# Seeding a scatter-add buffer with the residual divided by the gate

### What is the reference?

```python
ga = (2 * (ga >= 0) - 1) * jnp.maximum(jnp.abs(ga), 0.25)
gb = (2 * (gb >= 0) - 1) * jnp.maximum(jnp.abs(gb), 0.25)
h = _layernorm(x, axis=-1) * (1 + ca) + sa
x = x + ga * attention(h)
h = _layernorm(x, axis=-1) * (1 + cb) + sb
x = x + gb * experts(h)      # sum over 4 experts, each times its share
```

### What was edited?

The first of the two sums is no longer zeroed but for its last 128 rows: attention stores x1 divided by the second gate there. The reciprocal of the gate is made once, put behind the other rows of `mod_rows`, and loaded for each pair into `ke`. GpSimd makes the quotient behind each addition of x1, VectorE for the last pair. `x1_dram`, its load, and the third operation of the end are gone. The normalisation in place of x1 waits for the quotient rather than for the store.

```diff
-ZEROINGS = SUMS * -(-(TOK + P) // P * HID // STAGE)
+ZEROINGS = 1 + -(-(TOK + P) // P * HID // STAGE)
...
+        gate_inverse = ke[:].rearrange("p (b n) -> p b n", n=HID)
...
             def store_x1(j):
-                sp.wait_ge(s["x1_made"], j * PC + PC)
-                sp.dma_start(x1_dram[j * PT:(j + 1) * PT, :].rearrange("(c p) n -> p c n", p=P), x_res).then_inc(s["x1_out"], 16)
+                sp.wait_ge(s["xg_made"], j * PC + PC)
+                sp.dma_start(ys_dram[0][j * PT:(j + 1) * PT, :].rearrange("(c p) n -> p c n", p=P), acc_of(j)).then_inc(s["x1_out"], 16)
+
+            def load_inverse(j):
+                if j:
+                    sp.wait_ge(s["xg_made"], j * PC)
+                sp.wait_ge(s["sk_f"], PC * min(j + 2, PAIRS))
+                sp.dma_start(gate_inverse, of_batches(j, 4 * HID, 5 * HID)).then_inc(s["rg_in"], 16)
...
-            for n in range(SUMS):
-                sums = ys_dram[n].rearrange("(p r) n -> p (r n)", p=P)
-                for first in range(0, (TOK + P) // P * HID, STAGE):
...
+            sp.dma_start(ys_dram[0][TOK:TOK + P, :], wst[:, 1, 0:HID]).then_inc(s["zeroed"], 16)
+            sums = ys_dram[1].rearrange("(p r) n -> p (r n)", p=P)
+            for first in range(0, (TOK + P) // P * HID, STAGE):
...
-                sp.dma_start(x1_sb[:, i:i + 2, :], x1_dram.rearrange("(p i) n -> p i n", i=CH)[:, i:i + 2, :]).then_inc(s[f"back{i}"], 16)
...
             def K(j, c):
+                if c == 0 and j >= 2:
+                    act.wait_ge(s["xg_made"], (j - 1) * PC)
...
             def ln2_rows(j, first):
-                act.wait_ge(s["x1_out"], j * 16 + 16)
+                act.wait_ge(s["xg_made"], j * PC + PC)
...
+            def last_xg(j):
+
+                dve.wait_ge(s["rg_in"], j * 16 + 16)
+                for c in range(PC):
+                    dve.wait_ge(s["x1_made"], j * PC + c + 1)
+                    dve.tensor_tensor(acc_of(j)[:, c, :], x_res[:, c, :], gate_inverse[:, c // 2, :], ALU.mult).then_inc(s["xg_made"], 1)
...
             ln2_spread(j)
+            last_xg(j)
             full_counted()
...
                 dve.tensor_tensor(o, y_all[:, 0, i:i + 2, :], y_all[:, 1, i:i + 2, :], ALU.add).then_inc(s["o_sum"], 1)
                 dve.wait_ge(s["o_sum"], n + 1)
-                dve.tensor_tensor(o, o, gb_sb[:].unsqueeze(1).broadcast_to([P, 2, HID]), ALU.mult).then_inc(s["o_gated"], 1)
-                dve.wait_ge(s["o_gated"], n + 1)
-                dve.tensor_tensor(o, o, x1_sb[:, i:i + 2, :], ALU.add).then_inc(s["o_made"], 1)
+                dve.tensor_tensor(o, o, gb_sb[:].unsqueeze(1).broadcast_to([P, 2, HID]), ALU.mult).then_inc(s["o_made"], 1)
...
                 pool.tensor_tensor(x, acc_of(j)[:, c, :], x, ALU.add).then_inc(s["x1_made"], 1)
+                if c == 0:
+                    pool.wait_ge(s["rg_in"], j * 16 + 16)
+                pool.wait_ge(s["x1_made"], j * PC + (c + 1))
+                pool.tensor_tensor(acc_of(j)[:, c, :], x, gate_inverse[:, c // 2, :], ALU.mult).then_inc(s["xg_made"], 1)
```

More of the change, by code:

```diff
@@ L100, in adaln_block @@
 def adaln_block(nc, x_in, wqT, wkvT, woT, bqT, bkv, routerT, ebias, w_gu, w_down, cT, wmod, consts, out):
-    mod_rows = nc.dram_tensor("mod_rows", (B, 4 * HID), F32).ap()
-    x1_dram = nc.dram_tensor("x1_dram", (TOK, HID), F32).ap()
+    mod_rows = nc.dram_tensor("mod_rows", (B, 5 * HID), F32).ap()
     xs_dram = nc.dram_tensor("xs_dram", (SLOTS + P, ROW), F32).ap()
@@ L225, in adaln_block @@
             sb = lambda name, shape, dt=F32: combine.enter_context(nc.sbuf_tensor(name, shape, dt))
-            x1_sb = sb("x1_sb", [P, CH, HID])
             gb_sb = sb("gb_sb", [P, HID])
@@ L231, in adaln_block @@
         s = {n: ctx.enter_context(nc.semaphore(n)) for n in (
-            "x_ln1_in", "x_res_in", "ident_in", "bias_in", "router_in", "c_in", "mod_in0", "mod_in1", "wkv_in", "wst_in0", "wst_in1", "ga_in", "rows_in", "filled", "zero_made", "zeroed", "final_step", "x1_out",
+            "x_ln1_in", "x_res_in", "ident_in", "bias_in", "router_in", "c_in", "mod_in0", "mod_in1", "wkv_in", "wst_in0", "wst_in1", "ga_in", "rows_in", "filled", "zero_made", "zeroed", "final_step", "x1_out", "rg_in", "xg_made",
             "silu_exp", "silu_step", "gates", "gate_step", "modrow_out", "ones_made", "half_made",
@@ L242, in adaln_block @@
             "m_turned", "mT_hi", "mT_lo", "down_done", "y_made", "home_made", *(f"y_out{r}" for r in range(YR)),
-            "gap_made", *(f"back{i}" for i in range(CH)), "gb_in", "o_sum", "o_gated", "o_made", "o_out", "apart")}
+            "gap_made", *(f"back{i}" for i in range(CH)), "gb_in", "o_sum", "o_made", "o_out", "apart")}
         def fold_at(j, h):
@@ L403, in store_x1 @@
             def store_x1(j):
-                sp.wait_ge(s["x1_made"], j * PC + PC)
-                sp.dma_start(x1_dram[j * PT:(j + 1) * PT, :].rearrange("(c p) n -> p c n", p=P), x_res).then_inc(s["x1_out"], 16)
+                sp.wait_ge(s["xg_made"], j * PC + PC)
[5 more added lines that the diff above has]
+                sp.dma_start(gate_inverse, of_batches(j, 4 * HID, 5 * HID)).then_inc(s["rg_in"], 16)
             sp.wait_ge(s["gates"], 1)
-            sp.dma_start(mod_rows, gate_rows).then_inc(s["modrow_out"], 16)
-            sp.wait_ge(s["modrow_out"], 16)
+            sp.dma_start(mod_rows[:, 0:4 * HID], gate_rows).then_inc(s["modrow_out"], 16)
+            sp.dma_start(mod_rows[:, 4 * HID:5 * HID], ga_rows[0:B, 0, :]).then_inc(s["modrow_out"], 16)
+            sp.wait_ge(s["modrow_out"], 32)
             load_ga(0)
@@ L412, in _ @@
             sp.wait_ge(s["zero_made"], 1)
-            for n in range(SUMS):
-                sums = ys_dram[n].rearrange("(p r) n -> p (r n)", p=P)
-                for first in range(0, (TOK + P) // P * HID, STAGE):
-                    end = min(first + STAGE, (TOK + P) // P * HID)
-                    sp.dma_start(sums[:, first:end], wst[:, 1, 0:end - first]).then_inc(s["zeroed"], 16)
+            sp.dma_start(ys_dram[0][TOK:TOK + P, :], wst[:, 1, 0:HID]).then_inc(s["zeroed"], 16)
+            sums = ys_dram[1].rearrange("(p r) n -> p (r n)", p=P)
+            for first in range(0, (TOK + P) // P * HID, STAGE):
+                end = min(first + STAGE, (TOK + P) // P * HID)
+                sp.dma_start(sums[:, first:end], wst[:, 1, 0:end - first]).then_inc(s["zeroed"], 16)
+            load_inverse(0)
             for j in range(1, PAIRS):
@@ L435, in _ @@
                 load_rows(j)
+                load_inverse(j)
             def load_down(first, end, arrived):
@@ L954, in _ @@
             act.wait_ge(s["slots_made"], j)
-            act.wait_ge(s["x1_made"], CH)
+            act.wait_ge(s["x1_out"], 16 * PAIRS)
             act.wait_ge(s["dn_in0"], 32)
@@ L1021, in gate_part @@
                 if n == 8:
+                    dve.reciprocal(ga_rows[0:B, 0, :], gate_rows[:, 3 * HID:4 * HID])
                     dve.tensor_scalar(cb, cb, 1.0, None, ALU.add).then_inc(s["gates"], 1)
@@ L1230, in heads_out @@
                 elif h == 0 and j >= 2:
-                    dve.wait_ge(s["x1_made"], PC * (j - 1))
+                    dve.wait_ge(s["x1_out"], 16 * (j - 1))
                 dve.wait_ge(s["rn_step"], 2 * g + 2)
@@ L1486, in _ @@
                 n, o = i // 2, o_sb[:, i:i + 2, :]
-                dve.wait_ge(s[f"back{i}"], 16 * SUMS + 16)
+                dve.wait_ge(s[f"back{i}"], 16 * SUMS)
                 dve.tensor_tensor(o, y_all[:, 0, i:i + 2, :], y_all[:, 1, i:i + 2, :], ALU.add).then_inc(s["o_sum"], 1)
                 dve.wait_ge(s["o_sum"], n + 1)
-                dve.tensor_tensor(o, o, gb_sb[:].unsqueeze(1).broadcast_to([P, 2, HID]), ALU.mult).then_inc(s["o_gated"], 1)
-                dve.wait_ge(s["o_gated"], n + 1)
-                dve.tensor_tensor(o, o, x1_sb[:, i:i + 2, :], ALU.add).then_inc(s["o_made"], 1)
+                dve.tensor_tensor(o, o, gb_sb[:].unsqueeze(1).broadcast_to([P, 2, HID]), ALU.mult).then_inc(s["o_made"], 1)
         @block.gpsimd
@@ L1618, in _ @@
             pool.wait_ge(s["zeroed"], 16 * ZEROINGS)
+            pool.wait_ge(s["x1_out"], 16 * PAIRS)
             def between(t):
```

### What did one profiled run look like?

One profiled execution on the slowest core, in us unless ns is written; L12 is line 12 of the kernel. 1 busy time (PEld: TensorE's weight loads), 2 busy tenths in 40 slices (PEclk: granted clock), 3 DMA queues, 4 the chain that ended last, 5 costly groups with the idle time before them and its releaser, 6 DMA issues.

```text
span 690.7 us, 13448 instructions
## 1 busy us (share of the span) xinstructions
PE 576.5 (83%) x3388; PEld 487.3 (71%) x3389; DVE 454.4 (66%) x1378; ACT 377.1 (55%) x836; POOL 390.5 (57%) x413
## 2 busy tenths in 40 slices
PE   4898999999999999999899603299998999999900
PEld 3486788887787877888788502188877888889900
DVE  3513887678868788587987889567534455555518
ACT  4425776757756566654676676155544555555500
POOL 0324454326444286565668659347887777777720
PEclk9968999999999999999999955599999999999965
DMA  8211210803001021020094570248886767667669
GB/s 250 78 53 61 77 47 3 305 0 78 1 1 62 1 62 34 17 95 34 30 358 160 194 216 24 89 82 146 191 183 113 111 111 108 109 109 120 87 150 369
DMA packets 55895, 74.58 MB, mean 108 GB/s; under 512 B 7001, under 2 KB 43225, under 8 KB 55585
## 3 DMA queue, kind: packets, MB, share of 16 engines
q1 hardware_dynamic: 41248, 54.49, 25.8%
q0 software_dynamic: 14592, 19.44, 17.2%
HBM read 45.80 MB, written 30.49 MB: 110 GB/s over the span
## 4 chain that ended last, share of the span: by engine, by line
PE 50%; DMA 14%; DVE 13%; POOL 9%; issue 7%; ACT 4%; SPq 2%; DVEq 0%; POOLq 0%; ACTq 0%
DMA ys_dram<-y_sb,y_home 10%; PE ps_m L498 6%; PE ps_m L500 6%; PE ps_m L499 6%; PE ps_q L498 3%; PE ps_q L500 3%; PE ps_q L499 3%; PE ps_q L586 3%; POOL xs_dram L1557 3%; PE ps_d L498 3%; PE ps_q L590 2%; PE ps_q L588 2%; PE ps_d L499 2%; PE ps_d L500 2%; DVE wst L1239 2%
## 5 line engine op out<-in xcount | busy, mean ns | idle before, releaser
L1515 POOL TENSOR_TENSOR sq_lo<-qe,sq_hi 128x512 fp32r<-128x512 f32 x64 | 82.3, 1285 | 113.8 <-ACT sq_hi L765 110.5
L1615 POOL DMA_INDIRECT ys_dram<-y_sb,y_home x80 | 124.9, 1561 | 32.0 <-POOL carry_y L1614 16.8
L498 PE MATMUL ps_d<-kvwo,sq_hi 128*128 128x258 f32 x256 | 75.9, 297 | 12.7 <-POOL sq_lo L1515 6.8
L1215 DVE SCALAR_TENSOR_TENSOR qe<-ps_q,bq_sb,qe 128x512 f32<-128x512 f32 x64 | 47.9, 748 | 42.8 <-ACT qe L869 42.1
L1557 POOL DMA_INDIRECT xs_dram<-x_sb,pair_slots x64 | 66.1, 1033 | 16.0 <-issue 14.4
L867 ACT ACTIVATE qe<-ps_q,nbq_sb 128x512 f32<-128x512 f32 x64 | 44.0, 687 | 56.8 <-PE ps_q L590 56.6
L499 PE MATMUL ps_d<-kvwo,sq_hi 128*128 128x258 f32 x256 | 73.0, 285 | 0.0
L500 PE MATMUL ps_d<-kvwo,sq_lo 128*128 128x258 f32 x256 | 72.9, 285 | 0.0
L999 DVE TENSOR_TENSOR xT_lo<-ps_d,xT_hi 128x256 fp32r<-128x256 f32 x80 | 34.0, 425 | 54.0 <-ACT xT_hi L765 53.8
L498 PE MATMUL ps_q<-gu_hi,xT_hi 128*128 x160 | 65.8, 411 | 1.8 <-DVE xT_lo L999 1.7
L990 ACT ACTIVATE y_sb<-ps_m,y_gate 128x256 f32<-128x256 f32 x80 | 38.0, 475 | 53.3 <-DMA ys_dram<-y_sb,y_home 29.5
(11 more groups left out here) (236 smaller groups left out, 1711.3 us busy)
## 6 DMA issues: line engine op xcount, KB each, us to landing
xt<-xs_dram SPq DMA_DIRECT2D x80, 136.5 KB
gu_raw<-w_gu SPq DMA_DIRECT2D x16, 448.0 KB
x_sb<-x_in SPq DMA_DIRECT2D x8, 512.0 KB, 3.9
ys_dram<-wst SPq DMA_DIRECT2D x16, 256.0 KB, 4.4
y_all<-ys_dram SPq DMA_DIRECT2D x16, 256.0 KB, 6.2
dn_raw<-w_down SPq DMA_DIRECT2D x2, 1344.0 KB, 10.5
xs_dram<-xs_dram SPq DMA_DIRECT2D x16, 136.5 KB
wst<-wqT SPq DMA_DIRECT2D x8, 256.0 KB, 3.5
```

The costliest lines, as they stand in the source:

```text
L498: pe.matmul(dst, l_hi, r_hi, start=first, stop=False)
L1215: dve.scalar_tensor_tensor(qe[:, g % 2, :], ps_q[:, g % 2, :], bq1_sb[:, g % H:g % H + 1], qe[:, g % 2, :], ALU.add, ALU.max).then_inc(s[" ...
L1515: pool.tensor_tensor(sq_lo[:, g % 2, :], qe[:, g % 2, :], sq_hi[:, g % 2, :].bitcast(F32), ALU.subtract).then_inc(s["sq_lo"], 1)
L1615: pool.indirect_dma_start(ys_dram[(place - 2) % SUMS], bass.IndirectOffsetOnAxis(y_home[:, col:col + 1], 0), y_sb[:, r, :], None, bounds_c ...
```

### How long did it take before?

| | |
|---|---|
| time, median of 3 | 694.56 us (693.82 to 699.49) |
| profiled execution | 692.51 us, span 690.7 us |
| PE, DVE, ACT, POOL busy | 83%, 66%, 55%, 57% of the span |
| chain that ended last | PE 50%, DMA 14%, DVE 13%, POOL 9%, issue 7%, ACT 4% |
| 350 to 390 us (attention) | PE busy 36.61 of 40 us |
| 673 to 682 us (end) | DMA share 1.05, 403 GB/s |

### What did the forecast say?

The prediction took nearly full TensorE, fed sq_lo by GpSimd, to bound attention, and VectorE's chain the end, with transfers close. 694.6 + 7.8 - 6.4 = 696.0, put at 695.5 us for later idle time; range 689.5 to 699.5 us.

### Faster or slower?

Slower: a run takes 0.93% more time than it did.

The changed kernel took 700.85 us (median of 18 runs, 697.52 to 703.95), the kernel before 694.31 us beside it (18 runs, 690.71 to 699.49). The ratio is 1.0093, 95% interval 1.0075 to 1.011: slower by 6.5 us. The forecast was 695.5 us, range 689.5 to 699.5.

What follows compares the result with a forecast made beforehand.

Steps and rivals of the forecast that it cites:

- the discount: Attention, pairs 1 to 3: second sq_lo comes 3.1 us later, TensorE stands for an estimated 2.6 us a pair, 7.8 us.
- The end: Combination after attention: one of three VectorE operations and one of three loads go away, giving back about 6.4 us.
- What was hidden: After attention: the last pair's VectorE products, behind GpSimd's scatters, and the store, 3 us later, should cost nothing.
- The forecast's terms: Whole kernel: 7.8 us lost in attention, 6.4 us given back at the end, slightly less for later idle time.
- The strongest counter-case: Attention: TensorE's later waits absorb the first two pairs' delays, only the third's 3.1 us stays; kernel ends at 691.3 us.

Runs made afterwards that it cites:

- the repetition: The changed kernel run once more, unaltered, for a second trace, against the kernel before: 701.51 us beside 695.58, ratio 1.0083.

### Why the prediction missed

The forecast was 695.5 us; the change cost 6.5 us and took 700.85.

**The main cause was named, and its size was set too low.** GpSimd makes sq_lo, which TensorE needs for every head, and the change puts twelve products ahead of six of these in pairs 1 to 3. Each costs about 0.8 us with its gap, so 3.1 us a pair were forecast. The step that failed is the discount: that TensorE stands for only 2.6 us of the 3.1, 7.8 us in all, and that later idle time takes up yet a little more (0.5 us). In the traces the start of sq_lo falls back by 3.2, 3.6 and 3.3 us, 10.0 us in all, and from there to the end of attention the distance stays at 11.2 us. So TensorE stood for the whole of it, and the 3.1 us were themselves a little short. In pair 1 GpSimd itself catches up within one head, but TensorE had already waited (1.79 and 2.43 us), and at the next sq_lo the delay is there again in full. TensorE's wait for sq_lo rose from 6.8 to 15.5 us. With these twelve products left out, and the new loads, stores and waits kept, the kernel took 689.2 us and the last sq_lo was 0.3 us behind instead of 11.2. With the products alone added to the kernel before it took 703.94 us beside 695.68. That the products cost the time is shown both ways.

**The clock was put at nothing.** Both traces of the changed kernel have TensorE at half its clock for some 3 to 4 us behind waits for sq_lo: around 258 and 351 us in the first, around 164, 256 and 355 us in the second. The kernel with the products alone has it once (around 348 us). Of the four traces without products ahead of sq_lo or behind it, only one has it in pairs 1 to 3 (around 287 us), and there TensorE was busy for 10.00 of 10 us. In the first trace of the changed kernel this cost nothing that the starts show, as GpSimd's products went on meanwhile: in pair 3 TensorE waited 2.25 us, ran at 0.50, and waited 0.57 us again. In the second trace the clock fell only behind TensorE's last wait for the products (2.09 us), and another 1.0 us was lost.

**Where they stand, not how many there are.** With the same products placed together behind the sq_lo of the fourth head the kernel took 695.44 us, equal to the kernel before (0.996 to 1.003). In pair 1 they fell into 2.9 us in which GpSimd had waited for ScalarE, and cost 0.1 us; in pair 2 they cost 1.4 us. In pair 3 GpSimd had no idle time there, and they cost 4.0 us, more than ahead of sq_lo (3.3), with TensorE's clock at 0.53 in 353.5 to 357 us behind a wait of 2.86 us.

**The end gave back a little less than forecast.** 6.4 us were forecast; from the last scatter-add's issue to the end it took 24.0 and 24.4 us in two traces of the changed kernel, against 29.6, so 5.2 to 5.6 us. The forecast took 403 GB/s from about 2 us after the first load. But the transfers come up slowly: 191 GB/s in the first 3 us, 285 two stages later, and from 686 us on 367 to 408. The kernel before shows this too (180 GB/s in its first 3 us, then 267), so it could have been read ahead. VectorE waited for the second and third group of data (1.18 and 0.29 us), and with one operation less it was done 4.0 us before the end, where the kernel before had 2.8 us left for its last store. VectorE's last five groups went without a wait, yet from 686 us on the transfers were full (DMA share 1.03 to 1.06), and when VectorE was done about 1 MB of stores was left (an estimate: 0.8 us at 407, 1.5 us at 399 and 1.7 us at 66 GB/s). So the last stretch goes at the pace of the transfers. The Trainium skill (DMA: Bandwidth & Descriptors, Bandwidth) has 425 GB/s for a transfer of 16 MB from DRAM to on-chip memory. The fullest stretches here, at 394 to 408 with loads and stores together, come near it, but 6.3 MB in the 20.2 us from the first load to the end are 311.

**What was hidden stayed hidden.** VectorE's four products for the last pair took 1.43 us, and VectorE still waited 0.64 us for GpSimd after them. The later store and the smaller zeroing cost attention nothing that shows: with them kept and the twelve products left out, the last sq_lo was 0.3 us behind.

**What stays open.** The forecast's terms left a loss of 0.9 us. 10.0 less 5.4 us are 4.6 us, 6.5 were measured (5.2 to 7.6), and 5.9 in the repetition (3.4 to 8.2). Of the first trace's other steps, the start of attention (1.15 us) and four slow scatters (4 x 0.54 = 2.2 us) are not the change's: the second trace of the changed kernel lacks the first, and the kernel before shows the second too. The fallen clock accounts for 1.0 us in the second trace, for none in the first. The expert stage took 206.8 and 207.8 us from first to last scatter-add, against 206.1 and 205.2 before, but 208.3 in a kernel that differs from the one before at the end only. Without the products the kernel took 689.2 us, and the kernel before with only its end changed 689.55 us: the new loads, stores and waits cost nothing that shows. One or two microseconds are not settled; they go with the products or are chance.

The strongest counter-case, that only the third pair's delay would stay and the kernel end at 691.3 us, did not come: pairs 1 and 2 kept theirs in full.

### What carries over to other kernels?

When an engine's queue feeds the bottleneck in order, as here, count an operation put ahead of the feeding one at its whole length each time, unless the trace shows that engine idle just before that very operation; here a share of the bottleneck's later idle time was no discount. Look for a place later in the queue where the trace shows the engine waiting, and look in every round: what cost 0.1 us in pair 1 cost 4.0 us in pair 3, where the engine did not wait. Look at TensorE's granted clock behind each new wait. And when an operation leaves a stage that ends with transfers, work out the stage anew from the transfers' measured pace, its slow beginning included.

### What did the runs show of the hardware?

- GpSimd's product of two tiles of 128x256 took 0.71 us in a row (four in 2.83 us), VectorE's 0.36 (four in 1.43). The Trainium skill (GPSIMD Engine Reference, Engine selection) has elementwise work on two inputs about twice as slow on GpSimd, and the traces agree. The product of a tile with itself took 0.61 us on GpSimd, where that of two tiles took 0.73.
- TensorE's granted clock fell to half in some executions and not in others of the same kernel: behind waits of about 2 us for sq_lo (1.81 us ahead of 162 to 166 us, where it was 0.60, in the second trace of the changed kernel only), but also while TensorE was busy without a gap. In the second trace of the kernel before:

```profile
275.00:280.00 5.00, 4.88 (x33) 4.19 (x32) 3.36 (x9) 4.53 (x11) 1.62 (x2) 1.00 0.00 0
280.00:285.00 5.00, 5.00 (x32) 4.87 (x30) 1.62 (x5) 1.74 (x4) 3.85 (x5) 0.70 0.01 3
285.00:290.00 5.00, 5.00 (x22) 4.71 (x22) 1.38 (x2) 1.81 (x4) 0.19 (x1) 0.50 0.09 28
...
293.00:296.00 3.00, 3.00 (x21) 2.69 (x20) 1.31 (x3) 2.20 (x5) 0.88 (x1) 1.00 0.14 47
```

  The clock goes from 1.00 (2.4 GHz) to 0.50 (1.2 GHz) with no idle time in 280 to 290 us. That trace fell 4.8 us behind the kernel's first one here (from 0.4 ahead to 4.4 behind) and kept it; single runs of one kernel differ by as much (690.71 to 699.49 us).
- A scatter's instruction on GpSimd took 0.96 or 1.50 us, the same instruction of the same kernel in different executions (at 432.60 us in one trace of the kernel before, at 437.05 us in the other).
- A burst of loads of 256 KB began slowly in both kernels: 180 and 191 GB/s in the first 3 us, and 394 to 407 only from 9 and 7 us on.
